# Scores and projections of q and k in the four 64x64 quarters of TensorE's array, and the second part's loop written out

**Profiler page.** The page is one execution under the profiler, slowest core; times in us unless marked ns, Lnnn a source line. Parts: engine busy times, 40 slices in busy tenths (PEclk is TensorE's granted clock), DMA queues, the critical chain, the costliest instruction groups (busy, mean ns, idle before and its releaser), DMA issues.

```text
span 4419.1 us, 97953 instructions
## 1 busy us (share of the span) xinstructions
PE 3879.4 (88%) x29823; PEld 2532.1 (57%) x29823; DVE 2893.6 (65%) x7301; ACT 2354.4 (53%) x4519; POOL 2702.6 (61%) x3113
## 2 busy tenths in 40 slices
PE   4999999999999999999999999992299999999996
PEld 3665756657667576675766756651155555555553
DVE  4664756657667476664766756652288888888885
ACT  2454454554545545455454554541176666666664
POOL 3464556646555465554665546654377777777777
PEclk8999999999999999999999999995599999999998
DMA  4111211112112021121211211110122222222221
GB/s 104 27 33 29 57 36 38 41 34 54 37 36 53 24 50 37 36 47 31 50 37 35 57 28 43 38 33 15 39 79 74 75 75 74 74 74 75 72 66 28
DMA packets 498888, 214.88 MB, mean 49 GB/s; under 512 B 370755, under 2 KB 472632, under 8 KB 498538
## 3 DMA queue, kind: packets, MB, share of 16 engines
q1 hardware_dynamic: 434794, 157.05, 14.9%
q0 software_dynamic: 63744, 53.26, 4.2%
HBM read 91.70 MB, written 89.99 MB: 41 GB/s over the span
## 4 chain that ended last, share of the span: by engine, by line
PE 46%; DVE 18%; issue 11%; DMA 9%; ACT 6%; POOL 4%; SPq 2%; DVEq 2%; POOLq 1%; ACTq 0%
DMA out_y<-orow,ids 8%; PE banks L1548 5%; PE banks L1579 4%; PE banks L1625 3%; PE banks L1561 3%; POOL out_y L778 3%; PE banks L1611 3%; DVE weighed L1461 2%; PE banks L1589 2%; PE banks L1614 2%; PE banks L1533 2%; PE banks L1527 2%; PE banks L1641 2%; DVE mx L1093 2%; PE banks L1811 2%
## 5 line engine op out<-in xcount | busy, mean ns | idle before, releaser
L717 POOL DMA_INDIRECT rows_scratch<-rows,pos_u x1096 | 1076.3, 982 | 783.2 <-issue 658.9
L778 POOL DMA_INDIRECT out_y<-orow,ids x896 | 941.5, 1051 | 327.8 <-issue 236.5
L990 ACT ACTIVATE g<-banks,bst 128x512 f32<-128x512 f32 x896 | 566.2, 685 | 205.3 <-PE banks L1895 205.1
L822 ACT ACTIVATE probs<-probs 128x392 f32<-128x392 f32 x512 | 273.0, 536 | 640.1 <-DVE probs L1097 628.1
L686 POOL TENSOR_SCALAR k_heads<-k_sb,const 128x392 f32<-128x392 f32 x516 | 322.5, 639 | 408.3 <-issue 322.5
L1895 PE MATMUL banks<-xs,wst 128*128 128x512 f32 x1792 | 472.7, 406 | 82.9 <-DVE bst L1425 76.0
L1548 PE MATMUL banks<-k_heads,q_diag 128*128 128x196 f32 x2048 | 460.7, 348 | 16.8 <-issue 14.7
L1906 PE MATMUL banks<-g,w2st 128*64 128x512 f32 x1792 | 433.9, 605 | 0.0
L1895 PEld LDWEIGHTS banks<-xs,wst 128*128 128x128 f32 x1792 | 320.1, 188 | 181.4 <-issue 118.7
L697 POOL TENSOR_SCALAR v_heads<-v_tok,const 128x256 f32<-128x256 f32 x516 | 281.4, 568 | 176.8 <-DVE v_tok L1086 161.8
L1548 PEld LDWEIGHTS banks<-k_heads,q_diag 128*128 128x128 f32 x2048 | 326.6, 191 | 37.7 <-issue 19.4
(11 more groups left out here) (237 smaller groups left out, 7329.7 us busy)
## 6 DMA issues: line engine op xcount, KB each, us to landing
v_all<-v_tok SPq DMA_DIRECT2D x1032, 32.0 KB
rl<-rows_scratch SPq DMA_DIRECT2D x224, 136.0 KB, 2.1
w2st<-in_W2pair SPq DMA_DIRECT2D x224, 128.0 KB
x_in<-in_x SPq DMA_DIRECT2D x272, 98.0 KB
rows_scratch<-pad SPq DMA_DIRECT2D x16, 1632.0 KB, 7.9
rows_scratch<-rows,pos_u POOLq DMA_INDIRECT x1096, 2.2
out_y<-orow,ids POOLq DMA_INDIRECT x896
rows_scratch<-pad SPq DMA_DIRECT2D x1, 4352.0 KB, 17.1
```

Source lines behind the costliest of these rows:

```text
L717: nc.gpsimd.indirect_dma_start(rows_dram, bass.IndirectOffsetOnAxis(ap=pos_u[:, col:col + 1], axis=0), rows[:, col, :], None, bounds_check ...
L778: nc.gpsimd.indirect_dma_start(out_rows, bass.IndirectOffsetOnAxis(ap=ids[:, k % 4, r:r + 1], axis=0), orow[:, k % 4, r, :], None, bounds_ ...
L990: nc.scalar.activation(g[:, k % 2, j, :], bank(j), ACT.Gelu, bias=bst[:, k % 2, j % 2, j // 2:j // 2 + 1]).then_inc(g_done.h, 1)
```

**Old kernel.**

| what | value |
|---|---|
| median of 3 runs | 4427.61 us |
| profiled execution, its own time | 4420.99 us |
| its span in the trace | 4419.1 us |
| TensorE matmuls busy | 3879.4 us (88%) |
| VectorE busy | 2893.6 us (65%) |
| GpSimd busy | 2702.6 us (61%) |
| ScalarE busy | 2354.4 us (53%) |
| mean granted clock of TensorE | 0.958 of full speed |

**Computes.**

```python
qkv = xw.reshape(b, hw, C) @ qkv_w.T + qkv_b          # windows of 49 tokens, 4 heads of 16
v = ALPHA * v + shortcut
attn = softmax(einsum('bnqd,bnkd->bnqk', q, k) * HD ** (-0.5))
x_spa = einsum('bnqk,bnkd->bnqd', attn, v)
x_spa = 0.25 * (x_spa + conv3(v) + conv5(v) + conv7(v))
xo = BETA * x_spa + v
xo = layernorm(THETA * silu(xo @ ffn_in.T) @ ffn_out.T + xo)
t = t + tanh_scan(layernorm(t))                       # recurrent over 512 steps
t = t + top2_of_8_experts(layernorm(t))
```

**Patch.** Scores: the block-diagonal q tile becomes a dense one, and each unit's two matmuls of 128x128 weights become four of 64x64, one in each quarter of the array. One unit's scores now lie in banks 2 and 3, one pair of windows in each, so the next unit's scores wait until VectorE has subtracted this unit's maximum. The projections of q and k become four matmuls of 64x64 weights and 196 columns in the place of one of 128x128 and 392, written to banks 0 and 1; v becomes eight matmuls of 64 rows in the place of four of 128, also in banks 0 and 1. ScalarE writes q with one instruction in the place of two. Within a pass k is projected one unit later than q, and the turned rows move to bank 0 and one unit later. The next pass's k goes to banks 6 and 7. In the second part the hardware loop of each of the five engines is written out as straight code.

```diff
     conv_m = sa("conv_m", [128, CH, PAD])
     x_in = sa("x_in", [1584.10 2.31 POOL L686 TENSOR_SCALAR k_heads<-k_sb,const 128x392 f32<-128x392 f32 x4 [0.24 <-DMA rows_scratch<-rows,pos_u]
...
1596.27 2.33 POOL L686 TENSOR_SCALAR k_heads<-k_sb,const 128x392 f32<-128x392 f32 x4 [0.24 <-DMA rows_scratch<-rows,pos_u]
...
1606.82 2.31 POOL L686 TENSOR_SCALAR k_heads<-k_sb,const 128x392 f32<-128x392 f32 x4 [0.24 <-DMA rows_scratch<-rows,pos_u], GROUP, 2, 2, 8, CH])
     xT = sa("xT", [128, GROUP, 4, 8, PAD])
-    q_diag = sa("q_diag", [128, 2, 8, 2, PAD])
+    q_sb = sa("q_sb", [128, 2, 2, 4, PAD])
     k_sb = sa("k_sb", [128, 1, 8, TOK])
     k_heads = sa("k_heads", [128, 2, 8, HEADS, TOK])
     v_tok = sa("v_tok", [128, 2, 4, 2, CH])
...
                 last = nc.scalar.activation(xT[:, m, 2 * r + u, 4 * wh:4 * wh + 4, 0:TOK], src[:, r], ACT.Copy)
             last.then_inc(xt_done.h, 1)
 
-        def evacuate_qk(i, c):
+        def by_parity(wide, first=0):
+
+            return PS[:, first:first + 2, 0:4 * wide].rearrange("p j (q t) -> p j q t", t=wide)
+
+        def evacuate_q(i, c):
             act.wait_ge(q_mm.h, q_mm.upto(i, c + 1))
             act.wait_ge(s_mm.h, s_mm.upto(i, 4 * (c - 1)))
-            src = bank(0)[:, 0:CW].rearrange("p (w t) -> p w t", t=TOK)
-            for s in range(2):
-                p = slice(64 * s, 64 * s + 64)
-                last = nc.scalar.activation(q_diag[p, c % 2, :, s, 0:TOK], src[p], ACT.Identity,
-                                            bias=bq[p], scale=HD ** -0.5)
-            last.then_inc(q_done.h, 1)
+            nc.scalar.activation(q_sb[:, c % 2, :, :, 0:TOK], by_parity(TOK), ACT.Identity, bias=bq, scale=HD ** -0.5
+                                 ).then_inc(q_done.h, 1)
+
+        def evacuate_k(i, c):
             act.wait_ge(k_mm.h, k_mm.upto(i, c + 1))
             act.wait_ge(kh_done.h, kh_done.upto(i, c))
-            nc.scalar.activation(k_sb[:, 0].rearrange("p w t -> p (w t)"), bank(1)[:, 0:CW], ACT.Identity,
-                                 bias=bk).then_inc(k_done.h, 1)
+            nc.scalar.activation(k_sb[:, 0].rearrange("p (j q) t -> p j q t", j=2), by_parity(TOK, 6 * (c // CHUNKS)), ACT.Identity, bias=bk
+                                 ).then_inc(k_done.h, 1)
 
         def exponential(i, u):
             act.wait_ge(sub_done.h, sub_done.upto(i, u + 1))
...
             act.wait_ge(scattered[c].h, scattered[c].upto(i, 0))
             nc.scalar.activation(
                 rows[:].rearrange("p (q a b j) k -> p q a b j k", q=4, a=2, b=4)[:, :, c % 2, c // 2, :, 0:CH],
-                bank(1)[0:1584.10 2.31 POOL L686 TENSOR_SCALAR k_heads<-k_sb,const 128x392 f32<-128x392 f32 x4 [0.24 <-DMA rows_scratch<-rows,pos_u]
...
1596.27 2.33 POOL L686 TENSOR_SCALAR k_heads<-k_sb,const 128x392 f32<-128x392 f32 x4 [0.24 <-DMA rows_scratch<-rows,pos_u]
...
1606.82 2.31 POOL L686 TENSOR_SCALAR k_heads<-k_sb,const 128x392 f32<-128x392 f32 x4 [0.24 <-DMA rows_scratch<-rows,pos_u]].rearrange("p (q j k) -> p q j k", q=4, j=2), ACT.Copy).then_inc(trow_done.h, 1)
+                bank(0)[0:1584.10 2.31 POOL L686 TENSOR_SCALAR k_heads<-k_sb,const 128x392 f32<-128x392 f32 x4 [0.24 <-DMA rows_scratch<-rows,pos_u]
...
1596.27 2.33 POOL L686 TENSOR_SCALAR k_heads<-k_sb,const 128x392 f32<-128x392 f32 x4 [0.24 <-DMA rows_scratch<-rows,pos_u]
...
1606.82 2.31 POOL L686 TENSOR_SCALAR k_heads<-k_sb,const 128x392 f32<-128x392 f32 x4 [0.24 <-DMA rows_scratch<-rows,pos_u]].rearrange("p (q j k) -> p q j k", q=4, j=2), ACT.Copy).then_inc(trow_done.h, 1)
 
         for n in range(8):
             evacuate_xT(0, 0, n)
-        evacuate_qk(0, 0)
+        evacuate_q(0, 0)
+        evacuate_k(0, 0)
 
         def attention_part(i, preceded):
             for u in range(UNITS + 2):
                 if u % 4 == 0 and u // 4 + 1 < CHUNKS:
-                    evacuate_qk(i, u // 4 + 1)
+                    evacuate_q(i, u // 4 + 1)
+                if u % 4 == 1 and u // 4 + 1 < CHUNKS:
+                    evacuate_k(i, u // 4 + 1)
                 if u < UNITS:
                     exponential(i, u)
                 if u in (1, 2) and preceded:
...
 
             dve.wait_ge(vh_done.h, vh_done.upto(i, c - 1))
             dve.wait_ge(v_swapped[c % 2].h, v_swapped[c % 2].upto(i, 8 * (c // 2)))
-            nc.vector.tensor_tensor(v_tok[:, c % 2].rearrange("p q s k -> p (q s) k"),
-                                    bank(0).rearrange("p (n k) -> p n k", k=CH),
-                                    bv[:].unsqueeze(1).broadcast_to([128, 8, CH]), ALU.add).then_inc(v_done.h, 1)
+            nc.vector.tensor_tensor(v_tok[:, c % 2].rearrange("p q s k -> p s q k"),
+                                    PS[:, 0:2, 0:4 * CH].rearrange("p s (q k) -> p s q k", k=CH),
+                                    bv[:].unsqueeze(1).unsqueeze(1).broadcast_to([128, 2, 4, CH]), ALU.add
+                                    ).then_inc(v_done.h, 1)
 
         def less_max(i, u):
-            sc = bank(2 + u % 2)[:, 0:CW].rearrange("p (g k) -> p g k", k=TOK)
+            sc = PS[:, 2:4, 0:HEADS * TOK].rearrange("p j (h k) -> p j h k", k=TOK)
+            top = mx[:, u % 2, :].rearrange("p (j h) -> p j h", j=2)
             dve.wait_ge(s_mm.h, s_mm.upto(i, u + 1))
-            nc.vector.tensor_reduce(mx[:, u % 2, :], sc, AX.X, ALU.max).then_inc(max_done.h, 1)
+            nc.vector.tensor_reduce(top, sc, AX.X, ALU.max).then_inc(max_done.h, 1)
             dve.wait_ge(max_done.h, max_done.upto(i, u + 1))
 
             dve.wait_ge(pt_mm.h, pt_mm.upto(i, u - 2))
-            nc.vector.tensor_tensor(probs[:, u % 3].rearrange("p h j k -> p (h j) k")[:, :, 0:TOK], sc,
-                                    mx[:, u % 2, :].unsqueeze(2).broadcast_to([128, 8, TOK]), ALU.subtract
+            nc.vector.tensor_tensor(probs[:, u % 3].rearrange("p h j k -> p j h k")[:, :, :, 0:TOK], sc,
+                                    top.unsqueeze(3).broadcast_to([128, 2, HEADS, TOK]), ALU.subtract
                                     ).then_inc(sub_done.h, 1)
 
         def normalise(i, u):
...
         pe.wait_ge(prepared.h, PRIME + PREP_STEPS)
 
 
-        def project_qk(i, c):
-            x = xT[:, (c // 4) % GROUP, c % 4, :, 0:TOK]
+        def project(i, c, w, done, first=0):
+
+            for s in range(2):
+                held = slice(64 * s, 64 * s + 64)
+                x = xT[held, (c // 4) % GROUP, c % 4].rearrange("p (q j) t -> p q j t", j=2)
+                for j in range(2):
+                    to = slice(64 * (s ^ j), 64 * (s ^ j) + 64)
+                    last = mm(bank(first + j)[to, 0:4 * TOK].rearrange("p (q t) -> p q t", t=TOK), w[held, held],
+                              x[:, :, j, 0:TOK], start=True, stop=True)
+            last.then_inc(done.h, 1)
+
+        def project_q(i, c):
             if c % CHUNKS == 0:
                 pe.wait_ge(xt_done.h, xt_done.upto(i, c + 4))
                 pe.wait_ge(sq_done[2].h, sq_done[2].upto(i, c))
+            elif c == 1:
+                pe.wait_ge(v_done.h, v_done.upto(i, 1))
             else:
-                pe.wait_ge(v_done.h, v_done.upto(i, c))
-            mm(by_window(bank(0)[:, 0:CW]), wq[:], x, start=True, stop=True).then_inc(q_mm.h, 1)
-            if c > 0:
-                pe.wait_ge(k_done.h, k_done.upto(i, c))
-            if c > 1:
-                pe.wait_ge(trow_done.h, trow_done.upto(i, min(c - 1, CHUNKS)))
-            mm(by_window(bank(1)[:, 0:CW]), wk[:], x, start=True, stop=True).then_inc(k_mm.h, 1)
+                pe.wait_ge(trow_done.h, trow_done.upto(i, c - 1))
+
+            pe.sem_inc(passed.h, 1)
+            project(i, c, wq, q_mm)
+
+        def project_k(i, c):
+            if c < CHUNKS:
+                pe.wait_ge(q_done.h, q_done.upto(i, c + 1))
+
+            pe.sem_inc(passed.h, 1)
+            project(i, c, wk, k_mm, 6 * (c // CHUNKS))
 
         def project_v(i, c):
-
             pe.wait_ge(q_done.h, q_done.upto(i, c + 1))
+            pe.wait_ge(k_done.h, k_done.upto(i, c + 1))
+            if c == TOT_AT // 4 + 1:
+                pe.wait_ge(totals_done.h, totals_done.upto(i, 1))
+
+            pe.sem_inc(passed.h, 1)
             for q in range(4):
-                last = mm(bank(0)[:, 128 * q:128 * q + 128],
-                          xT[:, (c // 4) % GROUP, c % 4, 2 * q:2 * q + 2, :].rearrange("p a b -> p (a b)"),
-                          wv[:], start=True, stop=True)
+                for s in range(2):
+                    held = slice(64 * s, 64 * s + 64)
+                    last = mm(bank(s)[:, CH * q:CH * q + CH],
+                              xT[held, (c // 4) % GROUP, c % 4, 2 * q:2 * q + 2, :].rearrange("p a b -> p (a b)"),
+                              wv[held, held], start=True, stop=True)
             last.then_inc(v_mm.h, 1)
 
         def scores(i, u):
...
             if q == 0:
                 pe.wait_ge(q_done.h, q_done.upto(i, c + 1))
                 pe.wait_ge(kh_done.h, kh_done.upto(i, c + 1))
```

(60 more changed lines are left out.)

**Forecast.** TensorE and GpSimd were taken as nearly level in the attention, GpSimd as the bound in the second part. Savings of 2.9 us a pass, 46 us in 16, plus perhaps 10 us in the first, gave 4372 us (4320 to 4414).

**Outcome.** The kernel needs nearly the same time, 0.38% more.

The changed kernel takes 4442.38 us (median of 29 runs, 4411.33 to 4503.68) against 4426.41 us (29 runs, 4414.54 to 4442.69): the ratio is 1.0038, with a 95% interval of 1.0021 to 1.0056. It is a little slower, and its runs lie far apart. The ratio leaves out runs more than 1.5% above the fastest of their kernel; the medians hold all runs. In the diff above, timeline lines stand inside some brackets; what belongs there is a constant, 98, the number of rows that are turned at once (two windows of 49 tokens).

What follows compares the result with a forecast made beforehand.

Steps and rivals of the forecast that it cites:

- the sum: Whole kernel: 2.9 us saved a pass, 46 us in 16 passes, perhaps 10 us more in the first pass.
- The step that failed: Attention: for most of it the 0.35 us saved a unit only makes TensorE wait for GpSimd, whose work is unchanged.
- The savings at full clock: Attention of each pass: 2.9 us saved on the path, from the last chunk, the next pass's projections and the opening chunk.
- the last chunk: End of each attention, after GpSimd's last copies of k: four units' scores get shorter, saving 1.4 us a pass.
- the projections ahead of the next pass's first scores: Between passes: projections of the next pass's q, k and v get shorter, saving about 1.0 us a pass.
- the opening chunk: Start of each pass's attention: the first chunk gets shorter, saving about 0.5 us a pass.
- The 10 us of the first pass: First pass, which has no scatters: perhaps 10 us saved beyond the 46 us of the 16 passes.
- The size of the quarter matmuls: Scores and projections of q and k: streaming halves if four quarters run side by side, saving 0.35 us a unit.
- the strongest way to a slower kernel: Scores wait for VectorE's subtraction: 0.1 us in each of 512 units cancels the gain, slightly more gives 4440; slower overall 0.10.
- The second part: After the passes: GpSimd is always busy or issuing, written-out loops don't make its stores faster; zero, within some 5 us.

**Why the prediction was wrong.**

The prediction was 4372 us (4320 to 4414), a gain of 55 us. The kernel took 4442.38 us, 1.0038 of before. Its fastest execution took 4386.61 us at a mean clock of 0.950; the 56 us from there to the median go with the clock, and the other 15 us lie between the sum and an execution with mostly short falls of the clock.

**The main cause is TensorE's clock.** The change makes TensorE's work shorter, adds a wait, and so has it wait longer in the attention: its waits there, ahead of k and of the scores, were 45 us, and are 118 us ahead of q and of the scores. Beside such waits the granted clock falls from 2.4 to 1.2 GHz: beside a wait of 2.3 to 2.4 us for GpSimd's copies of k in 25 of 25 passes of two traces, for 3.4 to 13.7 us, and behind a pair of waits of less than 0.9 us in 4 of 26 passes, in 2 of them for 44.4 us, past the end of the attention, where TensorE sets the pace. One such long fall makes a pass 196.4 us long where the next takes 180.5. The mean clock is 0.954 to 0.960 in the kernel before and 0.914 to 0.942 in the changed kernel's timed runs, whose time moves by 35 us for each 0.01 along the line through 32 of its executions.

What shows that this is cause and not by-product: with two matmuls whose result nobody reads put ahead of six waits a pass, the changed kernel does more work and takes 4389.20 us, 0.9912 of the kernel before, where without them it took 1.0038 and 1.0052 of it; its clock is then 0.949 to 0.952. The time lost in a long fall is in the matmuls themselves, and not in waits: TensorE is busy for 44.40 of its 44.40 us, and a unit's scores show 0.93 us instead of 0.56. The Trainium skill (TensorE: Matmul & The Clock Gate, Part 1) says that a monitor of TensorE's busyness gates its clock and that throttled is half rate. The trace agrees on the half, 0.50. That the clock stayed low for 44.4 us in which TensorE was busy throughout, the busy time of the trace does not explain.

**The step that failed** is that for most of the attention a faster TensorE "only" waits for GpSimd, a wait that the sum put at nothing. It was right that it waits, and that GpSimd's pace would hardly change (copies of k 10.55 to 12.05 us apart in the second half of a pass, 10.55 to 12.17 before). It was wrong that such a wait is free: the clock fell beside it, and one long fall cost 16 us of a pass. The prediction took every duration from rows at full clock and never asked whether TensorE would keep it.

**The savings at full clock** came near in sum, and that by luck, since their parts did not come as said. A pass is about 2 us shorter (180.3 us in the median of the fastest execution's trace, against 182.4), where 2.9 was said: 1.4 in the last chunk, 1.0 in the projections ahead of the next pass's first scores and 0.5 in the opening chunk. By medians, the time from a convolution to the next first scores went from 86.9 to 86.5 us, so 0.4 and not 1.0; from there to the end of the last copies of k from 77.2 to 75.6, so 1.6 where GpSimd was to set the pace and only 0.5 was counted; and behind those copies nothing was gained. The 10 us of the first pass did not come either: the first convolution began at 167.66 us before, and at 176.57 and 171.08 in two traces of the changed kernel. Drawn out to the clock of before, 0.958, the line through the runs gives 4355 us, an estimate that lies beyond the runs; at 0.951 it gives 4380, where the kernel with six fillers took 4389 us.

**The size of the quarter matmuls** was overestimated: a unit's scores went from 0.77 to 0.50 us, 0.27 saved and not 0.35, and v got slower by 0.15 us a chunk. The Trainium skill (TensorEngine Tiling (Array Packing), Overview) gives four independent tiles in 64x64; in this trace their records follow each other three times as fast, not four: a unit's scores take 63 ns a record of 196 columns in quarters, against 193 ns with 128x128 weights.

**The last chunk** was to give 1.4 us a pass and gave nothing: from the last copies of k to the convolution it took 17.9 us before and 18.2 after. The new wait for the subtraction is the likely cause: the kernel before with that wait alone took 19.3 us there, and 4433.79 us against 4418.51 in all, 15 us more, with its clock unmoved. The prediction had named this as the strongest way to a slower kernel, with 0.1 us a unit; measured it is 0.03 us a unit, real but not the main cause.

**The second part** was said to stay within 5 us, because a loop written out would not make the stores faster. They became a little faster, 1035 ns each instead of 1048, and the part behind the last convolution is 6 to 12 us shorter in the traces with the loops written out. In timed runs with the loops written out alone the median is 3.9 us lower, with a ratio of 0.9992 (0.9980 to 1.0004), so that no more than some 9 us can be due to them.

Open: why a fall lasts 3 us in one pass and 44 in another, why the same pair of waits is followed by a long fall in 2 passes and by none in 22, and how the time lost divides among the waits for GpSimd's k and ScalarE's rows. The waits for VectorE's subtraction do not bring the falls by themselves: the kernel before with that wait alone spends 71.9 us in it and keeps its clock at 0.957 to 0.960. The quarter projections and the moved rows were not tried alone.

**What to carry to other kernels.**

When a faster TensorE will only wait for another engine, price the wait: look at the granted clock beside the gaps, and at what TensorE does next, because the stretch behind the gap can run at half speed, as it did here for up to 44.4 us. Where the times of a kernel spread, tabulate them against the mean granted clock of each run before explaining any one trace; the best execution can show a gain that the median does not have. Some matmuls that nobody reads, put only where TensorE waits anyway, can be worth more than they cost: in six places a pass the changed kernel took 0.9912 of before, in twenty 1.0024.

**What was not expected of the hardware.**

Behind two gaps of 0.85 and 0.87 us, 1.4 us apart, the clock went to 0.50 and stayed there for 44.4 us in which TensorE was busy throughout; behind two such gaps at the same place it did not fall in 22 other passes. A gap of 2.3 to 2.4 us ahead of the scores was accompanied by a fall in 25 of 25 passes. Extra matmuls made a kernel faster: 0.9912 of before instead of 1.0038 and 1.0052. Matmuls with 64x64 weights and 196 columns follow each other every 63 ns a record, against 193 ns a record for those with 128x128 weights and as many columns (0.77 us for four): twice as many records, and two thirds of the time.
